# Causal self-attention in a Perceiver layer: the zero block left out of the matmuls, outputs with queries on partitions, one division for eight heads

## The diff under test

With causal masking the block of query tile 0 against the keys of tile 1 is all zero. The change doesn't compute it. A head has 384 score columns instead of 512: the 256 of query tile 1, then the 128 of query tile 0. Mask product, exponentials, transposes (three instead of four) and the copy to SBUF take 384 columns; the maximum still goes over 512, with zeros standing in the last 128. Query tile 0 still owes the weight of the left-out keys: exp(-max), times the sum of the V rows of the second tile. These sums come from a product with a matrix of ones, and GpSimd multiplies them with exp(-max) once for eight heads.

V gets a column of ones for each head (33 columns), so that the product gives the sum of the weights too; ScalarE no longer accumulates it. The product is turned round: the transposed weights are the stationary operand (128 x 128) and V moves (33 columns), three products for each head; queries lie on partitions, and the outputs of eight heads fill one bank. VectorE divides eight heads at once, TensorE transposes the result (four blocks for each half of the heads), and ScalarE copies it. The projection with Wo does chunks 0 and 1 for both token tiles, then the transposes of the second half, then chunks 2 and 3. The scale 1/sqrt(T) moves from the mask into the split of the queries. The transposes trail the scores by two heads instead of three.

```diff
...
 SH, SD = 16, 32
 A_SCALE = 1.0 / TOK ** 0.5
 HPT = P // SD
-PR, T_LAG = 4, 3
+PR, T_LAG = 4, 2
+SHH = SH // 2
+TRI = 3 * P
 NE, HID = 8, 352
 ALLE = NE + 2
 HT = [128, 128, 96]
...
         xn16T = buf("xn16T", [P, 2, CT, TOK], fp16)
         aq = buf("aq", [P, 2, CT, TOK], fp16)
         ak = buf("ak", [P, 2, CT, TOK], fp16)
-        av = buf("av", [P, QT, DM], fp32)
+        av = buf("av", [P, QT, SH, SD + 1], fp32)
         anT = xnT
         lg = buf("lg", [P, QT, NE], fp32)
         gate16 = buf("gate16", [P, 2, CT, NE], fp16)
...
         comb = buf("comb", [P, QT, ALLE], fp32)
         att = ExitStack()
         buf = pool_of(att)
-        mask = buf("mask", [P, QT, TOK], fp32)
-        sm = buf("sm", [P, 2, QT, TOK], fp32)
-        pr = buf("pr", [P, PR, QT, TOK], fp32)
-        prT = buf("prT", [P, 2, QT, TOK], fp32)
+        mask = buf("mask", [P, TRI], fp32)
+        sm = buf("sm", [P, 2, 4 * P], fp32)
+        pr = buf("pr", [P, PR, TRI], fp32)
+        prT = buf("prT", [P, 2, TRI], fp32)
         nmax = buf("nmax", [P, SH, QT], fp32)
-        den = buf("den", [P, SH, QT], fp32)
-        rden = buf("rden", [P, SH, QT], fp32)
+        e0 = buf("e0", [P, SH], fp32)
+        vsum = buf("vsum", [P, SH, SD + 1], fp32)
+        rest = buf("rest", [P, SHH, SD + 1], fp32)
+        rden = buf("rden", [P, QT, SHH], fp32)
+        an = xn
         att.close()
         buf = pool_of(tail)
         silu = buf("silu", [P, 2, TOK], fp32)
...
             pool.wait_ge(s.pv_done, TOTAL)
-            pool.memset(mask[:, :, :], A_SCALE).then_inc(s.mask_done, 1)
+            pool.memset(mask[:, :], 1.0).then_inc(s.mask_done, 1)
             pool.memset(comb[:, :, :], 1.0 / WS).then_inc(s.mask_done, 1)
-            pool.wait_ge(s.mask_done, 2)
+            pool.memset(av[:, :, :, SD:SD + 1], 1.0).then_inc(s.mask_done, 1)
+            pool.memset(sm[:, :, TRI:4 * P], 0.0).then_inc(s.sm_zero, 1)
+            pool.wait_ge(s.mask_done, 3)
             pool.iota(lane[:, :], [[1, NE]], channel_multiplier=0, allow_small_or_imprecise_dtypes=True
                       ).then_inc(s.mask_done, 1)
-
-            pool.affine_select(out=mask[:, :, :], in_=mask[:, :, :], compare_op=ALU.is_ge, fill=0.0, base=0,
-                               pattern=[[P, QT], [-1, TOK]], channel_multiplier=1).then_inc(s.mask_done, 1)
+            for at, rows in ((0, P), (2 * P, 0)):
+                n = TRI - at if rows == 0 else 2 * P
+                pool.affine_select(out=mask[:, at:at + n], in_=mask[:, at:at + n], compare_op=ALU.is_ge, fill=0.0,
+                                   base=rows, pattern=[[-1, n]], channel_multiplier=1).then_inc(s.mask_done, 1)
             ln_pool(1)
-            for h in range(SH):
-
-                pool.wait_ge(s.a_rden, h + 1)
-                pool.tensor_tensor(out=pr[:, h % PR, :, :], in0=pr[:, h % PR, :, :],
-                                   in1=rden[:, h, :].unsqueeze(2).to_broadcast([P, QT, TOK]),
-                                   op=ALU.mult).then_inc(s.a_norm, 1)
+            for g in range(2):
+
+                heads = slice(g * SHH, (g + 1) * SHH)
+                pool.wait_ge(s.e0_ready, g + 1)
+                pool.wait_ge(s.v_sum_kept, 2)
+                if g:
+                    pool.wait_ge(s.rest_used, g)
+                pool.tensor_tensor(out=rest[:, :, :], in0=vsum[:, heads, :],
+                                   in1=e0[:, heads].unsqueeze(2).to_broadcast([P, SHH, SD + 1]),
+                                   op=ALU.mult).then_inc(s.rest_ready, 1)
             ln_pool(2)
...
                 act.wait_ge(s.qk_psum, 2 * QT - 1 + w)
                 for m in range(2):
                     act_.activation(dst[:, 0, 2 * m:2 * m + 2, :],
-                                    bank[2 * w + m][:, :].rearrange("p (a q) -> p a q", a=2), ACT.Copy
-                                    ).then_inc(s.qk_hi, 1)
+                                    bank[2 * w + m][:, :].rearrange("p (a q) -> p a q", a=2), ACT.Copy,
+                                    scale=1.0 if w else A_SCALE).then_inc(s.qk_hi, 1)
             def a_exps(h):
                 a = h % 2
-                act.wait_ge(s.a_masked, h + 1)
+                act.wait_ge(s.a_max, h + 1)
                 if h >= PR:
                     act.wait_ge(s.a_T, h - PR + 1)
-                for t in range(QT):
-                    act_.activation(pr[:, h % PR, t, :], sm[:, a, t, :], ACT.Exp,
-                                    bias=nmax[:, h, t:t + 1], accum_out=den[:, h, t:t + 1]
-                                    ).then_inc(s.a_exp, 1)
+                for t, cols in ((1, slice(0, TOK)), (0, slice(TOK, TRI))):
+                    act_.activation(pr[:, h % PR, cols], sm[:, a, cols], ACT.Exp,
+                                    bias=nmax[:, h, 1 - t:2 - t]).then_inc(s.a_exp, 1)
+                if h % SHH == SHH - 1:
+                    heads = slice(h + 1 - SHH, h + 1)
+                    act_.activation(e0[:, heads], nmax[:, heads, 1], ACT.Exp).then_inc(s.e0_ready, 1)
             def pT_kept(h):
                 a = h % 2
                 act.wait_ge(s.a_T, h + 1)
                 if h >= 2:
                     act.wait_ge(s.ao_psum, h - 1)
-                act_.activation(prT[:, a, :, :], bank[2 + a][:, :].rearrange("p (t q) -> p t q", t=QT), ACT.Copy
-                                ).then_inc(s.a_Tkept, 1)
+                act_.activation(prT[:, a, :], bank[2 + a][:, 0:TRI], ACT.Copy).then_inc(s.a_Tkept, 1)
+
+            def anT_kept(g):
+                act.wait_ge(s.an_T, g + 1)
+                act_.activation(anT[:, 2 * g:2 * g + 2, :],
+                                bank[4 + 2 * g][:, :].rearrange("p (c q) -> p c q", c=2), ACT.Copy
+                                ).then_inc(s.an_kept, 1)
             for h in range(SH + T_LAG):
                 if h >= T_LAG:
                     pT_kept(h - T_LAG)
                 if h < SH:
                     a_exps(h)
+                if h == SHH + T_LAG + 2:
+                    anT_kept(0)
+            anT_kept(1)
             act.wait_ge(s.gate_in, 16)
             act_.activation(gate16[:, 0, :, :], gate_sb[:, :, :], ACT.Copy, scale=WS).then_inc(s.gate_hi, 1)
...
                 for m in range(2):
                     dve.wait_ge(s.qk_hi, 2 * w + m + 1)
-                    vec.tensor_tensor(dst[:, 1, 2 * m:2 * m + 2, :],
-                                      bank[2 * w + m][:, :].rearrange("p (a q) -> p a q", a=2),
-                                      dst[:, 0, 2 * m:2 * m + 2, :], ALU.subtract).then_inc(s.qk_lo, 1)
-            dve.wait_ge(s.mask_done, 4)
+                    vec.scalar_tensor_tensor(out=dst[:, 1, 2 * m:2 * m + 2, :],
+                                             in0=bank[2 * w + m][:, :].rearrange("p (a q) -> p a q", a=2),
+                                             scalar=1.0 if w else A_SCALE, in1=dst[:, 0, 2 * m:2 * m + 2, :],
+                                             op0=ALU.mult, op1=ALU.subtract).then_inc(s.qk_lo, 1)
+            dve.wait_ge(s.mask_done, 6)
+            dve.wait_ge(s.sm_zero, 1)
             def masked(h):
                 a = h % 2
                 dve.wait_ge(s.a_psum, h + 1)
                 if h >= 2:
                     dve.wait_ge(s.a_exp, (h - 1) * QT)
-                then(vec.tensor_tensor(sm[:, a, :, :], bank[a][:, :].rearrange("p (t q) -> p t q", t=QT),
-                                       mask[:, :, :], ALU.mult))
-                vec.tensor_reduce(nmax[:, h, :], sm[:, a, :, :], AX.X, ALU.max, negate=True
+                vec.tensor_tensor(sm[:, a, 0:TRI], bank[a][:, 0:TRI], mask[:, :], ALU.mult
                                   ).then_inc(s.a_masked, 1)
-
-            def reciprocals(h):
-                dve.wait_ge(s.a_exp, (h + 1) * QT)
-                vec.reciprocal(rden[:, h, :], den[:, h, :]).then_inc(s.a_rden, 1)
+                dve.wait_ge(s.a_masked, h + 1)
+                vec.tensor_reduce(nmax[:, h, :], sm[:, a, :].rearrange("p (t q) -> p t q", t=QT), AX.X, ALU.max,
+                                  negate=True).then_inc(s.a_max, 1)
+
+            def a_kept(g):
+
+                dve.wait_ge(s.ao_psum, (g + 1) * SHH)
+                outs = [bank[4 + 2 * g + t][:, 0:SHH * (SD + 1)].rearrange("p (h d) -> p h d", h=SHH)
+                        for t in range(QT)]
+                dve.wait_ge(s.rest_ready, g + 1)
+                then(vec.tensor_tensor(rest[:, :, :], outs[0], rest[:, :, :], ALU.add))
+                outs[0] = rest[:, :, :]
+                for t in range(QT):
+                    then(vec.reciprocal(rden[:, t, :], outs[t][:, :, SD]))
+                    dst = an[:, t, g * SHH * SD:(g + 1) * SHH * SD].rearrange("p (h d) -> p h d", h=SHH)
+                    last = vec.tensor_tensor(dst, outs[t][:, :, 0:SD],
+                                             rden[:, t, :].unsqueeze(2).to_broadcast([P, SHH, SD]), ALU.mult)
+                    if t == 0:
+                        last.then_inc(s.rest_used, 1)
```

(109 more changed lines are left out.)

## What the kernel has to compute

```python
HEADS = 16
q = (x @ Wq).reshape(B, T, H, Dh)
k = (x @ Wk).reshape(B, T, H, Dh)
v = (x @ Wv).reshape(B, T, H, Dh)
scores = jnp.einsum('bthd,bshd->bhts', q, k)
mask = jnp.tril(jnp.ones((T, T), dtype=scores.dtype))
scores = scores * mask
attn = jax.nn.softmax(scores / T ** 0.5, axis=-1)
out = jnp.einsum('bhts,bshd->bthd', attn, v).reshape(B, T, H * Dh)
return out @ Wo
...
x = x + attn(_layernorm(x, axis=-1))
```

## Baseline

| what | value |
|---|---|
| time, median of three runs | 1032.67 us (1031.24 to 1034.09) |
| the profiled execution: its own time / its span in the trace | 1035.53 us / 1033.8 us |
| granted TensorE clock, mean of the execution | 0.992 |
| busy: TensorE, VectorE, ScalarE, GpSimd | 96%, 76%, 75%, 41% of the span |
| stretch 864 to 897 us (most of the heads), 33.00 us: TensorE, VectorE, ScalarE, GpSimd busy | 32.70, 18.93, 23.49, 14.83 us |
| granted clock in that stretch | 1.00 |

### Its profile

One profiled execution on the slowest core, in us unless ns is written; L12 is line 12 of the kernel. 1 busy time (PEld: TensorE's weight loads), 2 busy tenths in 40 slices (PEclk: granted clock), 3 DMA queues, 4 the chain that ended last, 5 costly groups with the idle time before them and its releaser, 6 DMA issues.

```text
span 1033.8 us, 22043 instructions
## 1 busy us (share of the span) xinstructions
PE 991.8 (96%) x8236; PEld 746.3 (72%) x8236; DVE 785.1 (76%) x1106; ACT 776.3 (75%) x1401; POOL 427.1 (41%) x299
## 2 busy tenths in 40 slices
PE   6887999989999999999999999999998999989998
PEld 3554678767777878777777878777787574477775
DVE  4776887876888788888878788888898356466775
ACT  3775998978998898898989898898996226434552
POOL 2664555544555555555555555555540003300000
PEclk9998999999999999999999999999999999999999
DMA  8121100000000000000000000000054540003550
GB/s 304 42 82 41 42 2 2 1 3 1 1 1 0 0 0 0 0 0 0 0 0 0 0 0 0 0 1 1 2 186 163 168 148 21 1 14 127 180 183 21
DMA packets 24054, 44.95 MB, mean 43 GB/s; under 512 B 1792, under 2 KB 12032, under 8 KB 23488
## 3 DMA queue, kind: packets, MB, share of 16 engines
q1 hardware_dynamic: 24000, 44.19, 12.4%
HBM read 43.66 MB, written 0.52 MB: 43 GB/s over the span
## 4 chain that ended last, share of the span: by engine, by line
PE 84%; DVE 6%; ACT 3%; issue 3%; POOL 3%; DMA 0%; ACTq 0%; POOLq 0%; DVEq 0%
PE bank L1278 10%; PE bank L1281 10%; PE bank L1280 10%; PE bank L1129 7%; PE bank L1131 7%; PE bank L1130 7%; PE bank L1248 5%; PE bank L1250 5%; PE bank L1249 5%; PE bank L1188 3%; PE bank L1165 2%; PE bank L1229 2%; PE bank L1387 1%; PE bank L1346 1%; DVE scores L921 1%
## 5 line engine op out<-in xcount | busy, mean ns | idle before, releaser
L1278 PE MATMUL bank<-ctx_hi,p 128*128 128x257 f16 x1024 | 281.2, 275 | 0.9 <-DVE p L929 0.7
L1281 PE MATMUL bank<-ctx_hi,p 128*128 128x257 f16 x1024 | 279.0, 272 | 0.0
L1280 PE MATMUL bank<-ctx_lo,p 128*128 128x256 f16 x1024 | 277.5, 271 | 0.0
L533 POOL TENSOR_TENSOR r_key<-norm,half_neg 128x4 f32<-128x4 f32 x128 | 222.8, 1740 | 102.9 <-DVE norm L905 100.6
L525 POOL TENSOR_TENSOR ksq<-ksq 128x512 f16<-128x512 f32 x128 | 164.8, 1288 | 236.7 <-ACT ksq L627 236.7
L662 ACT ACTIVATE scores<-bank,r_key 128x256 f32<-128x256 f32 x512 | 200.8, 485 | 0.0
L896 DVE SCALAR_TENSOR_TENSOR k<-bank,k 128x512 f16<-128x512 f32 x128 | 88.2, 689 | 122.4 <-ACT k L638 120.6
L921 DVE TENSOR_TENSOR scores<-scores,maxrow 128x1024 f32<-128x1024 f32 x128 | 157.2, 1228 | 0.6
L929 DVE TENSOR_TENSOR p<-scores,p 128x1024 f16<-128x1024 f32 x128 | 155.7, 1216 | 2.1 <-ACT p L648 2.0
L674 ACT ACTIVATE scores<-scores 128x1024 f32<-128x1024 f32 x128 | 137.9, 1077 | 11.0 <-DVE scores L921 10.7
L1248 PE MATMUL bank<-q,k 128*128 (+1 forms) x512 | 140.7, 275 | 0.5 <-ACT scores L662 0.5
(11 more groups left out here) (160 smaller groups left out, 1660.4 us busy)
## 6 DMA issues: line engine op xcount, KB each, us to landing
gu_raw<-in_L_ffn_w_gate_dram SPq DMA_DIRECT2D x8, 704.0 KB, 5.0
gu_raw<-in_L_ffn_w_up_dram SPq DMA_DIRECT2D x8, 704.0 KB, 7.6
stage<-in_L_xattn_Wq_dram SPq DMA_DIRECT2D x4, 1024.0 KB, 5.7
stage<-in_ctx_dram SPq DMA_DIRECT2D x4, 1024.0 KB, 11.3
wo_x<-in_L_xattn_Wo_dram SPq DMA_DIRECT2D x1, 4096.0 KB, 14.9
wd_raw<-in_L_ffn_w_down_dram SPq DMA_DIRECT2D x8, 512.0 KB, 5.2
stage<-in_L_xattn_Wk_dram SPq DMA_DIRECT2D x2, 1024.0 KB, 6.9
stage<-in_L_xattn_Wv_dram SPq DMA_DIRECT2D x2, 1024.0 KB, 5.6
```

Of the source, the lines that this page charges most:

```text
L533: pool.tensor_tensor(out=r_key[:, a, :], in0=norm[:, a, :], in1=half_neg[:, 0:PER], op=ALU.pow).then_inc(s.r_ready, 1)
L1278: mm(dst[:, 0:CD + 1], p16[:, a, 0, kt, cols], ctx_hi[:, tile, 0:CD + 1], start=j == 0 and kt == 0, stop=False)
L1280: mm(dst[:, 0:CD], p16[:, a, 0, kt, cols], ctx_lo[:, tile, :], start=False, stop=False)
L1281: last = mm(dst[:, 0:CD + 1], p16[:, a, 1, kt, cols], ctx_hi[:, tile, 0:CD + 1], start=False, stop=j == NCH - 1 and kt == PER - 1)
```

## Timing with the edit

Slower: a run takes 1.0% more time than it did.

Forecast was a gain of about 8 us; measured was a loss of 12. The changed kernel takes 1044.86 us (median of 9 runs, 1035.75 to 1046.49) against 1032.86 us of the kernel before (10 runs): a ratio of 1.0105, 95% interval 1.0078 to 1.0132. The profiled execution took 1047.47 us, its span is 1045.6 us, and its mean granted TensorE clock is 0.968, against 0.992 before.

The account below looks back on a forecast made before the run. The prediction took TensorE to bound the heads: 12.3 us saved over sixteen heads, less 1.5 us inside the stage and 3.0 at its end, about 7.8 us less. It forecast 1025.0 us, range 1021.5 to 1029.8 us.

Parts of the forecast that it names:

- TensorE bounds the heads, so work taken from it shortens the stage: In the heads: 2.33 us back to back on TensorE; what leaves it shortens the kernel until VectorE limits at about 1.24 us.
- A pass of 33 columns costs about 0.09 us, a head 1.56 us: Turned output products: six passes estimated at 0.55 us; with scores 0.57 and transposes 0.44 us, 0.77 us less a head.
- Every duration was taken at the full clock: Across the stage: durations came from the kernel before or estimates based on it; the sum had no clock term.
- the exposed weight loads: Output passes, strongest opposing case: 0.19 us each, a head 2.15 us, 2.9 us saved against 4.5 added, about 1034 us.
- About 3 us are added at the end of the stage: Projection does both tiles' first chunks, then waits for transposes (0.6 us), a copy (0.6 us) and two chunks (1.8 us).
- About 7.8 us less in sum: Whole chain: 12.3 us saved over sixteen heads, less 1.5 us inside the stage and 3.0 us at its end.
- the rest that was added in the stage: Inside the stage: sums of V, their copies, the first half's division and its transposes, about 1.5 us not hidden.

## Afterwards

### Why the prediction was wrong

The main cause of the loss is TensorE's clock. The change turns the output product round: instead of moving 256 query columns past 32 columns of weights, each pass loads 128 x 128 fp32 weights (192 ns) to move 33 columns. A few heads into the stage the granted clock fell from 1.00 to 0.50 (2.4 to 1.2 GHz) and stayed there for some 44 us. A head, which had dropped from 2.33 to 1.66 us, then took 3.02 us. With 99 columns moved in each pass instead of 33, and nothing else changed, the clock stayed at 1.00 through the heads, a head took 1.72 us and the kernel 1028.06 us instead of 1044.86. More work on the engine, less time. With passes of 33 columns but TensorE doing the work of the zero block again, the clock fell too (1057.91 us). With the zero block left out of TensorE's products and V still the weights, it stayed at 1.00.

Point by point:

- **TensorE bounds the heads, so work taken from it shortens the stage.** This held. In the chain the heads are TensorE back to back before and after. Leaving the zero block out of TensorE's products alone (without the share of the masked keys that the first 128 queries still owe) brought the kernel to 1025.88 us against 1032.47, with a head at 1.84 us and the clock at 1.00.
- **A pass of 33 columns costs about 0.09 us, a head 1.56 us.** Close: before the clock fell six passes took 0.59 us, 0.098 us each, and a head 1.66 us. The columns hardly count in that: six passes of 66 and 99 columns took 0.62 and 0.65 us.
- **Every duration was taken at the full clock: this step failed.** The forecast carried the durations of the kernel before, where the granted clock was 1.00, into a stage whose engine would do something else; the clock was no term of its sum. In the stage it fell to 0.50, and the head that was put at 1.56 us took 3.02 us. The forecast named the exposed weight loads as the risk and priced them only as time (about 1034 us), not as passes with so few columns that the clock could be lost. The measured 1044.86 us lies well above even that, because the whole stage slowed down: three transposes of unchanged shape took 0.83 us instead of 0.48, six passes 1.12 instead of 0.59.
- **About 3 us are added at the end of the stage.** Right at the full clock, which a kernel with 66 columns moved in each pass kept up to there. From the end of the last output product to the first residual addition it was 3.67 us before (896.96 to 900.63) and 6.66 us with 66 columns a pass (886.80 to 893.46).
- **About 7.8 us less in sum.** Too much, even without the clock. With 66 columns a pass the stage took 42.80 us (850.66 to 893.46) against 47.84, so 5.0 us less; the kernel took 1028.25 us against 1032.47. The heads gave 16 x (2.33 - 1.70) = 10.1 us instead of 12.3, and the rest that was added in the stage comes to 10.1 - 3.0 - 5.0 = 2.1 us instead of 1.5, which is a remainder and was not measured by itself.

The chain of the kernel with 66 columns, for the last two points (L1395 is the V projection, L1469 the projection with Wo, L1446 the transposes of the second half):

```profile
850.66 3.44 PE bank L1395 x8
...
886.80 3.51 PE bank L1469 x8
890.31 0.45 PE bank L1446 x4
890.79 0.61 ACT xnT L756
...
891.44 2.00 PE bank L1469 x4
893.46 0.70 DVE x L1106
```

So the saving was there, worth about 4 us of the kernel, and a cost that the forecast did not have took 16.6 us (1044.86 less 1028.25). The executions of the changed kernel agree: the one with a mean clock of 0.981 took 1035.75 us, those near 0.970 about 1045 us.

The Trainium skill, "TensorE: Matmul & The Clock Gate", Part 1, says that the array's clock has two levels and follows how busy the engine has been recently, and its section "HAM oscillation" tells of clocks lost over pauses. The trace agrees on the two levels, 0.50 and 1.00. The loss in the heads came without such a pause: the records count the engine as 1.00 busy in each microsecond from 859 to 863, right before the fall, while the kernel before was 0.43 busy in one microsecond at the same place and kept its clock. So the busy share of the records doesn't tell whether the clock is kept: an engine that is fully busy there can lose it.

What stays open is why the columns matter. The runs show that more columns behind the same loads keep the clock up; they don't tell whether it is the columns, the arithmetic done on them or something else that goes with them.

### What to carry to other kernels

Before a product is turned round, compare what each weight load moves: here passes of 33 columns behind full loads cost the clock of the whole stage, also for neighbours of unchanged shape. Read the granted clock by stretch first when a kernel with less work is slower. Where the columns hardly count in the time of such passes, moving more of them is nearly free (33 to 99 columns cost 0.06 us a head) and can be the cure. The other way is to drop only the work that is zero and leave the operands as they were: that took 1025.88 us here, but this kernel left out the masked keys' share for the first 128 queries, and what putting it back would cost was not measured.

### What was not expected of the hardware

More work made the kernel faster: tripling the columns of a product took 1044.86 us to 1028.06 us. In the changed kernel the clock came back only well into the projection (908 us, with 512-column products from 902.36 us on), so these too ran at half speed for 5.6 us: eight of their instructions took 6.37 us, against 3.65 us before.

The clock was lost a second time there, in the layer norm behind the stage. Its windows (stretch, its length, busy us and instructions of PE, PEld, DVE, ACT and POOL, granted clock, DMA share, GB/s):

```profile
914.00:916.00 2.00, 0.66 (x4) 0.42 (x4) 0.55 (x1) 0.33 (x1) 0.33 (x1) 1.00 0.00 0
916.00:918.00 2.00, 0.86 (x25) 0.90 (x26) 1.67 (x3) 0.27 (x1) 0.00 (x0) 1.00 0.00 0
918.00:920.00 2.00, 1.67 (x20) 1.40 (x17) 1.20 (x4) 0.00 (x0) 0.55 (x1) 0.56 0.00 0
```

TensorE was little busy from 914 to 918 us: the projection of the second token tile no longer fills that wait. In the kernel with only the zero block left out of TensorE's products, which kept that projection in its place, the clock was 1.00 there. From the first residual addition to the first full expert block it was 20.8 us before (900.63 to 921.40) and 21.3 us after (911.88 to 933.17), so 0.5 us longer. The kernels with 66 and 99 columns lost the clock there too (21.2 and 22.2 us for that stretch), and were faster all the same.
